# Forward Legendre product in 32 wide matmuls, with copies from quadrant to quadrant and all mode loads queued at once

**Profile.** The page is one execution under the profiler, slowest core; times in us unless marked ns, Lnnn a source line. Parts: engine busy times, 40 slices in busy tenths (PEclk is TensorE's granted clock), DMA queues, the critical chain, the costliest instruction groups (busy, mean ns, idle before and its releaser), DMA issues.

```text
span 389.5 us, 8077 instructions
## 1 busy us (share of the span) xinstructions
PE 298.7 (77%) x3134; PEld 152.3 (39%) x3134; DVE 276.4 (71%) x525; ACT 193.3 (50%) x283; POOL 211.5 (54%) x189
## 2 busy tenths in 40 slices
PE   1753549745996488999989999899999996549950
PEld 1653538632432122333334333244332356536540
DVE  5864234868993398789975888945899557665496
ACT  2696333734552423555554455463555644354840
POOL 6940000230392177897978778696579951073063
PEclk9995596986999669999999999999999999955995
DMA  6985561000694015745139344066343000000002
GB/s 195 374 324 199 191 242 63 3 0 0 245 361 157 0 55 190 277 138 193 76 111 322 134 168 138 9 225 261 109 162 109 1 2 0 2 0 3 3 30 81
DMA packets 14845, 50.16 MB, mean 129 GB/s; under 512 B 2644, under 2 KB 3544, under 8 KB 13400
## 3 DMA queue, kind: packets, MB, share of 16 engines
q1 hardware_dynamic: 14808, 49.66, 35.3%
HBM read 48.34 MB, written 1.31 MB: 127 GB/s over the span
## 4 chain that ended last, share of the span: by engine, by line
PE 37%; DVE 16%; ACT 4%; issue 3%; DVEq 0%; ACTq 0%
PE PC L647 11%; PE PA L633 6%; PE PA L634 5%; PE PC L599 3%; PE PA L637 3%; PE PA L638 3%; DVE Wm L1335 2%; DVE stats L1149 1%; PE PC L637 1%; PE PC L638 1%; ACT Wm L951 1%; DVE stats L1156 1%; DVE stats L1150 1%; PE PC L557 1%; DVE Wm L1151 1%
## 5 line engine op out<-in xcount | busy, mean ns | idle before, releaser
L1076 POOL TENSOR_TENSOR regL<-Wm 128x512 f32<-128x512 f32 x114 | 149.8, 1345 | 52.7 <-issue 28.3
L951 ACT ACTIVATE Wm<-PA,inv 128x512 f32<-128x512 f32 x128 | 87.0, 687 | 86.7 <-PE PA L634 86.3
L1335 DVE SCALAR_TENSOR_TENSOR Wm<-PA,inv,Wm 128x512 f32<-128x512 f32 x86 | 62.9, 744 | 29.6 <-ACT Wm L951 21.8
L647 PE MATMUL PC<-regL,w 128*64 128x512 f32 x256 | 70.4, 631 | 2.8 <-ACT regL L906 2.8
L633 PE MATMUL PA<-regL,w1s 128*128 128x512 f16 x128 | 50.3, 393 | 0.7 <-ACT Wm L951 0.5
L634 PE MATMUL PA<-regL,w1s 128*128 128x512 f16 x128 | 49.7, 388 | 0.0
L637 PE MATMUL PA<-regL,w2s 128*128 128x512 f16 x86 | 33.6, 391 | 12.8 <-DVE Wm L1335 12.8
L1335 DVE SCALAR_TENSOR_TENSOR Wm<-PC,inv,Wm 128x512 f32<-128x512 f32 x42 | 31.3, 744 | 11.1 <-ACT Wm L951 10.2
L633 PEld LDWEIGHTS PA<-regL,w1s 128*128 128x128 f16 x128 | 12.7, 100 | 57.0 <-ACT Wm L951 44.0
L638 PE MATMUL PA<-regL,w2s 128*128 128x512 f16 x86 | 33.6, 391 | 0.0
L1050 POOL PARTITION_ALL_REDUCE amaxr<-amax x3 | 1.1, 376 | 56.5 <-DVE amax L288 49.1
(11 more groups left out here) (219 smaller groups left out, 549.8 us busy)
## 6 DMA issues: line engine op xcount, KB each, us to landing
Wm<-gate_rows SPq DMA_DIRECT2D x63, 512.0 KB, 4.3
Wm<-in_modes SPq DMA_DIRECT2D x8, 1024.0 KB, 8.5
Wm<-in_w SPq DMA_DIRECT2D x2, 1024.0 KB, 6.3
res<-in_x SPq DMA_DIRECT2D x4, 256.0 KB, 3.8
Wm<-in_pct_inv SPq DMA_DIRECT2D x1, 1024.0 KB, 7.8
out<-res SPq DMA_DIRECT2D x4, 256.0 KB, 2.5
Wm<-in_pct_fwd SPq DMA_DIRECT2D x1, 512.0 KB, 5.8
w<-in_w SPq DMA_DIRECT2D x1, 512.0 KB
```

What stands on the lines that cost most here:

```text
L647: last = mm(yp[C * half:C * half + C, :], w3[:, e, :], hid[(2 * it + half) % HSL], start=(e == 0), stop=(e == E0 - 1))
L951: acti(ssb[u % 4], h1p[u % 2], ACT.Silu, scale=inv[:, S_W1:S_W1 + 1]).then_inc(silu_ok, 1)
L1076: nc.gpsimd.tensor_tensor(hid[u % HSL], tsb[u % 4], gbc[it % RING][:, half * CH:(half + 1) * CH], ALU.mult).then_inc(hid_ok, 1)
L1335: v.scalar_tensor_tensor(out=tsb[u % 4], in0=h2p[u % 3], scalar=inv[:, S_W2:S_W2 + 1], in1=ssb[u % 4], op0=ALU.mult, op1=ALU.mult).then_in ...
```

**Timings so far.**

| | before |
|---|---|
| median of 3 runs | 392.45 us (391.64 to 393.19) |
| span of the profiled execution | 389.5 us |
| TensorE busy / weight loads | 298.7 us (77%) / 152.3 us |
| VectorE / ScalarE / GpSimd busy | 276.4 / 193.3 / 211.5 us |
| DMA, 0 to 10, 10 to 20, 20 to 30, 30 to 40 us | 204, 369, 330, 206 GB/s |
| granted clock, 20 to 30, 30 to 40, 40 to 50, 50 to 60 us | 1.00, 0.52, 0.63, 0.89 |

**Computes.**

```python
xf = jnp.fft.rfft(x, axis=-1) * (2.0 * jnp.pi / nlon)
x_spec = jnp.einsum('lmt,bctm->bclm', pct * w, xf)          # forward Legendre product
out_block = jnp.einsum('bilm,iolm->bolm', x_spec, wc)       # mode product, 32 orders m, 32 degrees l
xf_out = jnp.einsum('lmt,bclm->bctm', pct, out_spec)        # inverse Legendre product
out = jnp.fft.irfft(xf_out, n=nlon, axis=-1) * nlon
```

**Modification.** The forward product takes both parts r together as 64 columns and all 128 columns of PB, so 32 matmuls replace 256; the two halves of the orders stand on the two partition halves of PA. ScalarE copies r = 0 and VectorE r = 1, each from one quadrant to all four, in eight copies of 32x512 that start when the whole product is done. The filling of Gm is set later in ScalarE's program. Layer norm scratch moves to regG, the Legendre tables to the buffers w1s and w2s, and the mode loads wait for nothing.

```diff
-        xc += [Wm[0][:, i * CH:(i + 1) * CH].rearrange("p (t c) -> p t c", c=C) for i in range(4)]
-        sq += [Wm[3][:, i * CH:(i + 1) * CH].rearrange("p (t c) -> p t c", c=C) for i in range(4)]
+        xc += [regG[:, i * CH:(i + 1) * CH].rearrange("p (t c) -> p t c", c=C) for i in range(4)]
+        sq += [regG[:, (4 + i) * CH:(5 + i) * CH].rearrange("p (t c) -> p t c", c=C) for i in range(4)]
...
-        pfw = Wm[7][:, 0:NM * NM].rearrange("p (m l) -> p m l", m=NM)
-        piv = Wm[6][:, :].rearrange("p (x k) -> p x k", k=W)
+        pfw = w1s[:, :, :].rearrange("p a n -> p (a n)").bitcast(F32)[:, 0:NM * NM].rearrange("p (m l) -> p m l", m=NM)
+        piv = w2s[:, :, :].rearrange("p a n -> p (a n)").bitcast(F32).rearrange("p (x k) -> p x k", k=W)
...
+        def spectrum_of(mh, r, q):
+
+            p0 = C * mh + 32 * r
+            return PA[p0:p0 + 32, :].rearrange("p (m b l) -> p m b l", m=NM // 2, b=B)[:, :, :, q * LP:(q + 1) * LP]
+
+        def spread_to(mh, r, q):
+
+            ms = slice(mh * (NM // 2), (mh + 1) * (NM // 2))
+            return Lb[32 * q:32 * q + 32, :, ms, q, r * B:(r + 1) * B].rearrange("p l m b -> p m b l")
...
-            sp.dma_start(piv, t["pct_inv"]).then_inc(piv_in, 16)
...
-            modes(1)
-            modes(2)
-            sp.wait_ge(ln_vs, 4)
-            modes(3)
-            sp.wait_ge(xt_ps, 4)
-            modes(0)
-            modes(4)
-            modes(5)
-            sp.wait_ge(legendre_ok, 4)
-            modes(7)
-            sp.wait_ge(inv_ok, 4)
-            modes(6)
+            for lp in range(4):
+                modes(lp)
+            sp.dma_start(piv, t["pct_inv"]).then_inc(piv_in, 16)
+            for lp in range(4, LP):
+                modes(lp)
...
-            for m in range(NM):
-                for r in range(2):
-                    col = (m * 2 + r) * B * LP
-                    for q in range(LQ):
-                        last = mm(PA[32 * q:32 * q + 32, col:col + B * LP], XF[:, 2 * m + r, :],
-                                  PB[:, m, :, q * LP:(q + 1) * LP], start=True, stop=True)
-                if m % 8 == 7:
-                    last.then_inc(spec_ps, 1)
+            for i in range(NM // 2):
+                for mh in range(2):
+                    m = mh * (NM // 2) + i
+                    last = mm(PA[C * mh:C * mh + C, i * P:(i + 1) * P],
+                              XF[:, 2 * m:2 * m + 2, :].rearrange("p r c -> p (r c)"),
+                              PB[:, m, :, :].rearrange("p b l -> p (b l)"), start=True, stop=True)
+            last.then_inc(spec_ps, 1)
...
-                if hi == 1:
-                    pe.wait_ge(spec_a, 4)
-                    pe.wait_ge(spec_d, 4)
...
-                    if hi == 0 and m % 8 == 0:
-                        pe.wait_ge(spec_a, m // 8 + 1)
-                        pe.wait_ge(spec_d, m // 8 + 1)
+                    if hi == 0 and m % 16 == 0:
+                        pe.wait_ge(spec_a, m // 16 + 1)
+                        pe.wait_ge(spec_d, m // 16 + 1)
...
-            def spectra(k):
-
-                act.wait_ge(spec_ps, k + 1)
-                for q in (0, 1):
-                    qs = slice(32 * q, 32 * q + 32)
-                    last = acti(Lb[qs, :, 8 * k:8 * k + 8, q, :].rearrange("p l m x -> p m x l"),
-                                PA[qs, k * CH:(k + 1) * CH].rearrange("p (m x l) -> p m x l", m=8, x=8), ACT.Copy)
+            def spectra(mh):
+
+                act.wait_ge(spec_ps, 1)
+                for q in range(LQ):
+                    last = acti(spread_to(mh, 0, q), spectrum_of(mh, 0, q), ACT.Copy)
                 last.then_inc(spec_a, 1)
...
             inverse_operand(0)
-            inverse_operand(1)
             act.wait_ge(zeroed, 3)
             spectra(0)
-            inverse_operand(2)
             spectra(1)
-            inverse_operand(3)
-            spectra(2)
-            spectra(3)
+            inverse_operand(1)
...
+                if k in (1, 3):
+                    inverse_operand(2 + k // 2)
...
-                for q in (2, 3):
-                    qs = slice(32 * q, 32 * q + 32)
-                    last = v.tensor_copy(Lb[qs, :, 8 * k:8 * k + 8, q, :].rearrange("p l m x -> p m x l"),
-                                         PA[qs, k * CH:(k + 1) * CH].rearrange("p (m x l) -> p m x l", m=8, x=8))
+                for q in range(LQ):
+                    last = v.tensor_copy(spread_to(mh, 1, q), spectrum_of(mh, 1, q))
...
-                if k == 0:
-                    dve.wait_ge(spec_ps, 4)
```

More of the change, by code:

```diff
@@ L1171, in tiles, with spectra @@
                 return res[:, k * PAIR:(k + 1) * PAIR, :]
-            def spectra(k):
-                dve.wait_ge(spec_ps, k + 1)
-                for q in (2, 3):
-                    qs = slice(32 * q, 32 * q + 32)
-                    last = v.tensor_copy(Lb[qs, :, 8 * k:8 * k + 8, q, :].rearrange("p l m x -> p m x l"),
-                                         PA[qs, k * CH:(k + 1) * CH].rearrange("p (m x l) -> p m x l", m=8, x=8))
+            def spectra(mh):
+                dve.wait_ge(spec_ps, 1)
+                for q in range(LQ):
+                    last = v.tensor_copy(spread_to(mh, 1, q), spectrum_of(mh, 1, q))
                 last.then_inc(spec_d, 1)
@@ L1205, in _ @@
             dve.wait_ge(zeroed, 3)
-            for k in range(4):
-                spectra(k)
+            spectra(0)
+            spectra(1)
             def combine(k):
```

**After the run.** The edit saved 3.9% of the run time.

| | before | after |
|---|---|---|
| median | 392.82 us (391.64 to 395.02, 4 runs) | 377.48 us (376.83 to 377.87, 4 runs) |
| ratio | | 0.9608, 95% interval 0.9575 to 0.9642 |
| span of the profiled execution | 389.5 us | 374.9 us (its own time: 376.83 us) |
| instructions | 8077 | 7177 |
| TensorE busy | 298.7 us | 292.2 us |

The kernel became 3.9% faster. In the profiled executions the last combination ends 14.4 us earlier, the first expert matmul starts 14.3 us earlier, and the span is 14.6 us shorter: all but 0.2 us of it is won up to the last combination, and nothing is given back later.

The account below looks back on a forecast made before the run. TensorE was taken as bound by its instruction stream, then ScalarE as the chain: last combination at 50.7 us against 64.1, 13.4 us earlier, less 1 us for idle clock and new holes, 12.4 us; predicted 380 us, range 376 to 386.5.

Parts of the forecast that it names:

- TensorE is held by its instruction stream, not by arithmetic: Forward Legendre product and mode product: TensorE waits 2.1 to 4.6 us between bursts for instructions; 512 matmul records become 64.
- The wide product takes 4.4 us and ends near 28.9 us: Forward Legendre product, 24.30 to 40.85 us before: 4.4 us expected from the inverse product's 8.7 us for 128 records.
- Copies between partition quadrants cost 1.02 us each, as those within a quadrant: After the whole forward product, ScalarE and VectorE each do eight 32x512 copies of 1.02 us, done at 37.1 us.
- Then ScalarE is the chain, three fills and eight pairs of scalings, and the last combination ends at 50.7 us: After the copies: fills of 2.0 us and scaling pairs of 0.85 us, 12.8 us together, then 0.75 us; 64.1 before.
- the 47 to 50 us forecast for it: End of TensorE's mode product, still with holes, claimed to fit under ScalarE's work.
- Idle clock and new holes cost 1 us: Allowance of 1 us taken off the 13.4 us gain for idle clock and new holes, leaving 12.4 us.
- 13.4 and 12.4 were forecast: Gain in us: last combination 13.4 earlier; whole kernel 12.4 after 1 us off, with weight preparation and expert loop shifting along.
- The early loads put all weights in by about 30 us and cost nothing: Mode loads at the rates of before bring all modes in by about 30 us, at no cost.
- The feared loss, copies between quadrants at three times the price: Strongest way to lose: strided quadrant copies, 16 us more, with later holes, giving about 396 us; slower had chance 0.04.

**Why the prediction came out right, and where a step missed.**

The prediction said 380 us, between 376 and 386.5; the kernel took 377.48 us, ratio 0.9608 (0.9575 to 0.9642).

The main cause is that TensorE has 448 fewer matmul records, 896 instructions with their weight loads, to be brought to it in a stage where it waited for instructions. Before, TensorE stood 19.6 us of the stretch from 24 to 62 us in stops that no semaphore explains and that come after every 126 to 128 records; after, it stood 4.9 us, and 5.0 us of waiting for copies were new. So 9.7 of the 14.4 us won in this stage are less waiting. Most of the rest is shorter work: the bursts of the forward product took 7.0 us and now 3.71, those of the mode product 11.6 and now 10.5, in part because the granted clock was 0.83 from 30 to 50 us and not 0.52 to 0.63. Each stop, in the kernels before and after and in all five experiments, 29 in all, ends 2.3 to 2.9 us after a packet of 16 KB starts on the queue of instructions. Two runs show that the number of instructions is the cause. With 192 spare records put into a wait of the new kernel, where their own 2.05 us of work cost nothing, the kernel took 382.64 us instead of 377.48, and the stage ended 5.9 us later. With the load part of the change alone, and the old product, it took 391.61 us against 390.96 for the kernel before, timed beside it.

Step by step:

- *TensorE is held by its instruction stream, not by arithmetic.* Right. The prediction took this from stops that had no named releaser; that they stand at the same counts of records in each kernel, that each ends behind an instruction packet, and that three such packets of 16 KB disappear, now shows it. The Trainium skill, "Runtime: NRT & Kernel Launch", section "Instruction fetch mechanics", says that an engine's instructions come in blocks of 16 KiB, 256 instructions, which the sequencer fetches by its own DMA queue; the traces agree (128 matmuls with 128 weight loads between stops, 0.39 MB in 24 packets). The same section holds the cost of crossing a block to be mostly hidden. Here it was not: with the narrow product, blocks came 3.4 to 6.5 us apart while TensorE used one up in 1.5 to 3.6 us, and the measurement decides.
- *The wide product takes 4.4 us and ends near 28.9 us.* It took 3.71 and ended at 27.86; 24.30 plus 4.4 is also 28.7 and not 28.9. The 4.4 came from the mean of the inverse product, which held time at a lower clock (48 of its records took 3.90 us at a granted clock of 0.50); the wide product ran at the full granted clock.
- *Copies between partition quadrants cost 1.02 us each, as those within a quadrant.* They took 1.03 to 1.04 us and were done at 36.37 us, where 37.1 was forecast.
- *Then ScalarE is the chain, three fills and eight pairs of scalings, and the last combination ends at 50.7 us.* It ended at 49.74. ScalarE was busy 11.96 of the 12.6 us from 36.4 to 49. TensorE finished the mode product at 48.06 us, and ScalarE waited 0.4 us for it: that this fitted under ScalarE's work was partly luck, as no sum stood behind the 47 to 50 us forecast for it, and with the spare records above TensorE set the end. With the loads of the expert weights put off until the whole mode product is done, TensorE's last stop shrank from 3.65 to 1.46 us and the stage ended only 0.25 us earlier (0.6 allowing for a start 0.34 us later).
- *Idle clock and new holes cost 1 us.* This is the term that was mis-sized: it cost nothing. After 4.4 us of waiting the granted clock did fall, to a mean of 0.57 from 32 to 36 us (mostly the lower of its two levels, 1.2 GHz), and the first sixteen orders took 3.62 us where the next took 1.99. But they were done at 35.92 us, and the copies that the next ones wait for ended at 36.37. What was won at 50 us arrived at the end: 14.4 us there, 14.6 us in the span, where 13.4 and 12.4 were forecast. The new holes, 4.9 us, were nearly all behind ScalarE's work, which waited 0.4 us for TensorE.
- *The early loads put all weights in by about 30 us and cost nothing.* The last ones landed at 32.71 us, and TensorE first needed the half to which they belong at 38.29. They did not cost, but the step overlooked what they bring. With the wide product and the mode loads behind their old waits the kernel took 380.10 us, ratio 0.9715: about 1.1% of the time hangs on the early loads, though with the old product they changed nothing and in neither case does TensorE wait for weights. In the traces the reason is again the instruction stream. With loads still running at 229 to 413 GB/s from 32 to 40 us one more stop, of 2.27 us, appeared in TensorE's work, and the stage ended 3.6 us later.

The feared loss, copies between quadrants at three times the price, did not occur.

Open remain two points. In pieces of the instruction stream beside few loads (4 to 20 GB/s) a packet of instructions starts 1.0 to 1.1 us after the end of the stop before, and beside loads that run throughout (about 250 GB/s and more) 3.2 to 4.6 us after it. So beside transfers it is the packet that starts later; why it does, and how the queues share the engines, was not tried. And when the wide matmuls were cut into four of 32 columns, the kernel took 385.48 us, but most of that came from a product slowed to 35 ns a record, so that run doesn't separate form from number.

**What to carry to other kernels.**

Look in a trace for stops of a busy engine that no semaphore explains and that repeat after equal counts of instructions, and compare their ends with the packets of the instruction queue: here they were the instruction stream running dry. There, fewer and larger instructions paid though the arithmetic stayed the same, and small "free" instructions in a wait were not free. Heavy loads beside such a stretch can lengthen the stops without any engine waiting for the data. After such a cut look for the engine that was close behind: here ScalarE, which left about half a microsecond to win from a last stop that got 2.2 us shorter.

**What the runs showed of the hardware.**

TensorE's instructions came in packets of 16 KB (0.39 MB in 24), one for each 256 instructions or so. A stop for want of them ended 2.3 to 2.9 us after its packet started, in all 29 stops of seven traces.

Matmul records of small operands have different prices by form, at the full granted clock: with 32 columns of weights and 32 moving, four side by side on the quadrants, 151 records took 1.48 us, 10 ns each; with 64 columns of weights and 32 moving, two side by side, 151 took 5.27 us, 35 ns each; with 64 and 128 moving, 64 took 3.71 us, 58 ns each. A quarter of the columns thus cost 60% of the time.

ScalarE and VectorE read one partition quadrant of PSUM and wrote another quadrant of SBUF at the price of staying within one: 1.03 to 1.04 us for 32x512 against 1.02.
